# Wider table rows in DRAM, and the edge packing of the first tile spread over two later steps

### What does this kernel compute?

```python
def reference(x, adj, L0_gnn_W, L0_gnn_a, L1_gnn_a):
    ...
        Wh = h @ W
        a1, a2 = (a[:F_OUT, 0], a[F_OUT:, 0])
        e = (Wh @ a1)[:, None] + (Wh @ a2)[None, :]
        e = jax.nn.leaky_relu(e, negative_slope=ALPHA)
        scores = jnp.where(adj > 0, e, jnp.float32(NEG_INF))
        attention = jax.nn.softmax(scores, axis=1)
        h_prime = attention @ Wh
        return jax.nn.elu(h_prime)
    ...
        h_prime = attention @ h
        return jax.nn.relu(h_prime)
    h = jnp.maximum(_layernorm(x, axis=-1), 0.0)
    x = x + _L0_gnn_ref(h, adj, L0_gnn_W, L0_gnn_a)
    h = jnp.maximum(_layernorm(x, axis=-1), 0.0)
    x = x + _L1_gnn_ref(h, adj, L1_gnn_a)
    return x
```

### What does the change do?

In DRAM a row of either table has 66 columns in place of 65 (RG = D + 2), as it has in SBUF; so have the gathered rows. The tail of 56 tiles lies in DRAM with the 56 rows of one partition behind one another. Tile 0's first unit is packed in step 1, as before. Its other four units were packed in step 2, ahead of tile 1's; now units 1 and 2 are packed in step 2 behind tile 1's, and units 3 and 4 in step 3 behind tile 2's, and tile 0's index is made at the end of step 3. Tile 0 gets a values buffer of its own, and the columns of PSUM at which other tiles' edges are packed move from 64 to 128. The scores of the wide tile no longer share a condition with the wait for `s1_made`.

```diff
-FIRST_UNITS, LATER_UNITS = range(0, 1), range(1, len(HEAD_UNITS[0]))
...
+LATE_ORDER = [*range(TILES)]
+WIDE_UNITS = {2: [1, 2], 3: [3, 4]}
...
+def packs_of(n):
+    last = [(n - 1, u) for u in range(1 if n - 1 == WIDE else len(units_of(n - 1)))]
+    return last + [(WIDE, u) for u in WIDE_UNITS.get(n, [])]
+
+PACKED = {at: k + 1 for k, at in enumerate(at for n in range(1, TILES + 1) for at in packs_of(n))}
+INDEX_ORDER = [*range(1, max(WIDE_UNITS)), WIDE, *range(max(WIDE_UNITS), TILES)]
+INDEXED = {p: k + 1 for k, p in enumerate(INDEX_ORDER)}
...
-    RG = D + 1
+    RG = R
...
-        values = [sb(f"values{b}", [P, 3 * SLOTS], F16) for b in range(2)]
+        values = [sb(f"values{b}", [P, 3 * KMAX], F16) for b in range(2)]
+        wide_values = sb("wide_values", [P, 3 * SLOTS], F16)
...
-            at = 64 + 3 * c
+            at = (64 if tile.wide else 128) + 3 * c
...
-                    pool.wait_ge(indexed, w.back(2).p + 1)
+                    pool.wait_ge(indexed, INDEXED[w.back(2).id])
...
@@ others (VectorE) @@
-                if n <= HEAD:
-                    if t2 and t2.wide:
-                        yield from place_of(t2, LATER_UNITS)
-                    if t1:
-                        yield from first_of(t1)
-                        yield from place_of(t1, FIRST_UNITS if t1.wide else range(len(t1.units)))
+                if n <= HEAD and t1:
+                    yield from first_of(t1)
+                    yield from place_of(t1, [u for p, u in packs_of(n) if p == t1.p])
...
-                if n <= HEAD:
-                    if t2 and t2.wide:
-                        yield from index_of(t2)
-                    if t1 and not t1.wide:
-                        yield from index_of(t1)
+                if n <= HEAD and t1 and not t1.wide:
+                    yield from index_of(t1)
+                    if n in WIDE_UNITS:
+                        yield from place_of(Tile(WIDE), WIDE_UNITS[n])
+                    if n == max(WIDE_UNITS):
+                        yield from index_of(Tile(WIDE))
...
@@ step (TensorE) @@
-                if n <= HEAD:
-                    if t2 and t2.wide:
-                        pack_edges(t2, LATER_UNITS)
-                    if t1:
-                        starts(t1)
+                if t1 and n <= HEAD:
+                    starts(t1)
...
                 if t1 and n <= HEAD:
-                    pack_edges(t1, FIRST_UNITS if t1.wide else range(len(t1.units)))
+                    pack_edges(t1, [u for p, u in packs_of(n) if p == t1.p])
+                if n in WIDE_UNITS:
+                    if n > 2:
+                        pe.wait_ge(targeted, INDEXED[(n - 1) // 2 * 2])
+                    pack_edges(Tile(WIDE), WIDE_UNITS[n])
```

More of the change, by code:

```diff
@@ L198, in until @@
         return max(0, k + 1 - LATE + sum(k >= c for c in CATCH_UP))
-    return [Window(u) for u in range(until(s - 1), until(s))]
+    return [Window(u, LATE_ORDER) for u in range(until(s - 1), until(s))]
 def steps_until(lag):
@@ L242, in sem, with chunks_in @@
             return ctx.enter_context(nc.semaphore(name))
-        def chunks_in(part, parts, but=None):
-            return max(chunks_of(t) for t in range(NT) if t % parts == part and t != but)
+        def chunks_in(part, parts, orders, but=None):
+            return max(chunks_of(order[p]) for order in orders for p in range(part, NT, parts) if order[p] != but)
         def by_tile(ap, width=D):
@@ L298, in gat_kernel @@
         flag = sb("flag", [1, 1], I32)
-        rows = [sb(f"rows{r}", [P, chunks_in(r, ROWS) * RG]) for r in range(ROWS)]
+        rows = [sb(f"rows{r}", [P, chunks_in(r, ROWS, [LATE_ORDER]) * RG]) for r in range(ROWS)]
         masks = [sb(f"mask{k}", [P, SEG * P], BF16) for k in range(MASKS)]
@@ L304, in gat_kernel @@
         leaky = kept
-        scores = [sb(f"scores{r}", [P, chunks_in(r, RING, WIDE) * P]) for r in range(RING)]
+        scores = [sb(f"scores{r}", [P, chunks_in(r, RING, [LATE_ORDER, SECOND], WIDE) * P]) for r in range(RING)]
         top = sb("top", [P, 8])
@@ L477, in edges_at, with values_of @@
         def edges_at(tile, c, n=1):
-            at = 64 + 3 * c
+            at = (64 if tile.wide else 128) + 3 * c
             return (edges_ps, starts_ps)[tile.par][:, at:at + 3 * n]
+        def values_of(tile):
+            return wide_values if tile.wide else values[tile.par]
         def scores_of(tile):
@@ L1067, in take @@
                 n = cur.slots
-                triples = values[cur.par][:, 0:3 * n].rearrange("p (k v) -> p k v", v=3)
+                triples = values_of(cur)[:, 0:3 * n].rearrange("p (k v) -> p k v", v=3)
                 r_i = ranked[:, 0:n].bitcast(I32)
@@ L1079, in take @@
                 dve.sem_inc(counted, 1)
-                if cur.p >= 2:
-                    dve.wait_ge(edged, cur.unit - len(units_of(cur.p - 1)))
+                if cur.p >= 3:
+                    dve.wait_ge(edged, PACKED[cur.p - 2, 0])
                 c.inc(V.tensor_scalar(triples[:, :, 1], exponent[:, 0:n], 127.0 * WORDS, 0.0, ALU.subtract, ALU.max))
@@ L1091, in index_of @@
             def index_of(t):
-                dve.wait_ge(edged, t.unit + len(t.units))
+                dve.wait_ge(edged, PACKED[t.p, len(t.units) - 1])
                 n = t.chunks
@@ L1107, in first_of @@
                 yield
-                if cur.p >= 2:
-                    dve.wait_ge(indexed, cur.p - 1)
-                    dve.wait_ge(targeted, cur.p - 1)
+                if cur.p >= 3:
+                    dve.wait_ge(indexed, INDEXED[cur.p - 2])
+                    dve.wait_ge(targeted, INDEXED[cur.p - 2])
                 dve.wait_ge(firsts, cur.p + 1)
@@ L1116, in place_of @@
                     r, chunks = cur.units[u]
-                    if cur.unit + u >= 2:
-                        dve.wait_ge(edged, cur.unit + u - 1)
-                    V.tensor_scalar(place[(cur.unit + u) % 2][:, 0:8 * r + chunks * P],
+                    at = PACKED[cur.p, u]
+                    if at >= 3:
+                        dve.wait_ge(edged, at - 2)
+                    V.tensor_scalar(place[at % 2][:, 0:8 * r + chunks * P],
                                     edge_no[:, KMAX - 8 * r:KMAX + chunks * P],
@@ L1131, in make_mask @@
                     dve.wait_ge(L.s2_spread, g + 1 - MASKS)
-                dve.wait_ge(targeted, t.p + 1 if L.n == 0 else NT)
+                dve.wait_ge(targeted, INDEXED[t.id] if L.n == 0 else NT)
                 for c in range(n):
@@ L1270, in ahead @@
                 t1 = Window(n).back(1)
+                for w in late_of(n):
+                    if w.back(TOP) and len(w.back(TOP).segments) == 1:
+                        yield from score(L, w.back(TOP))
                 if t1:
@@ L1277, in ahead @@
                             make_mask(L, w.back(MASK), k)
-                    if w.back(TOP) and len(w.back(TOP).segments) == 1:
-                        yield from score(L, w.back(TOP))
                 if t1:
@@ L1286, in others @@
                 windows = late_of(n)
-                t1, t2 = Window(n).back(1), Window(n).back(2)
-                if n <= HEAD:
-                    if t2 and t2.wide:
-                        yield from place_of(t2, LATER_UNITS)
-                    if t1:
-                        yield from first_of(t1)
-                        yield from place_of(t1, FIRST_UNITS if t1.wide else range(len(t1.units)))
+                t1 = Window(n).back(1)
+                if n <= HEAD and t1:
+                    yield from first_of(t1)
+                    yield from place_of(t1, [u for p, u in packs_of(n) if p == t1.p])
                 for w in windows:
@@ L1308, in others @@
                             dve.wait_ge(first_table.summed, 1)
+                        if w.back(SCORE).p == 0:
                             dve.wait_ge(s1_made, 1)
@@ L1592, in starts @@
                 if t.p >= 2 and t.par == 0:
-                    pe.wait_ge(targeted, t.p)
+                    pe.wait_ge(targeted, INDEXED[t.p - 1])
                 nu = len(t.units)
@@ L1603, in pack_edges @@
                     slot, chunk = (sum(at[j] for at in t.units[:u]) for j in range(2))
-                    pe.wait_ge(placed, t.unit + (u + 1))
+                    pe.wait_ge(placed, PACKED[t.p, u])
                     for c in range(chunks):
@@ L1607, in pack_edges @@
                             src, v = 8 * r - k + c * P, 3 * (8 * slot + k)
-                            last = T.matmul(edges_at(t, chunk + c), place[(t.unit + u) % 2][:, src:src + P],
-                                            values[t.par][:, v:v + 3], start=(k == 0), stop=(k == 8 * r - 1))
+                            last = T.matmul(edges_at(t, chunk + c), place[PACKED[t.p, u] % 2][:, src:src + P],
+                                            values_of(t)[:, v:v + 3], start=(k == 0), stop=(k == 8 * r - 1))
                     last.then_inc(edged, 1)
@@ L1664, in step @@
                 L, B = layers[0], first_table
```

(2 more changed lines are left out.)

### Where does the old version spend its time?

How to read it: one execution, slowest core, us unless ns; L and a number is a source line. 1 busy time by engine, 2 the same in 40 slices (tenths; PEclk the granted TensorE clock), 3 DMA queues, 4 the chain that set the end, 5 groups by cost and what they waited for, 6 DMA issues and landing times.

```text
span 1242.7 us, 20885 instructions
## 1 busy us (share of the span) xinstructions
PE 725.0 (58%) x6221; PEld 484.9 (39%) x6221; DVE 653.2 (53%) x3962; ACT 700.3 (56%) x931; POOL 450.6 (36%) x608
## 2 busy tenths in 40 slices
PE   0755278778777777776777777766221001009886
PEld 0444146655433333443434334435111001009876
DVE  7752054356666666665666666657700000006998
ACT  4552056557888988887888888863200000007775
POOL 0032642023424242423334242426577777710000
PEclk9866587778889999877887998885555555558998
DMA  8599276579999999999999999940121111100000
GB/s 357 229 192 312 31 263 235 187 280 366 387 392 421 418 418 421 410 382 383 385 398 381 410 419 417 399 143 17 23 27 27 27 27 27 27 11 6 18 23 24
DMA packets 51125, 289.54 MB, mean 233 GB/s; under 512 B 27232, under 2 KB 29152, under 8 KB 34496
## 3 DMA queue, kind: packets, MB, share of 16 engines
q1 hardware_dynamic: 32096, 274.89, 54.8%
q0 software_dynamic: 10688, 11.14, 6.2%
q10 hardware_dynamic: 8224, 2.13, 2.3%
HBM read 281.76 MB, written 6.36 MB: 232 GB/s over the span
## 4 chain that ended last, share of the span: by engine, by line
PE 22%; DVE 20%; issue 15%; DMA 8%; another core or an unknown queue 7%; ACT 4%; ACTq 4%; POOL 2%; DVEq 1%; POOLq 0%
PE packed L1584 11%; DMA adj<-in_adj 7%; ACTq L453 4%; PE sum_ps L1653 3%; ACT signs L791 3%; PE s_ps L1628 2%; PE edges_ps L1608 2%; DVE found L1024 2%; PE starts_ps L1608 1%; DVE ranked L1063 1%; ACT scores L803 1%; DVE place L1120 1%; DVE probsT L1180 1%; DVE lower L1047 1%
## 5 line engine op out<-in xcount | busy, mean ns | idle before, releaser
L791 ACT ACTIVATE signs<-adj,minus_half 128x4096 bf16<-128x4096 int32 x128 | 473.7, 3701 | 101.0 <-issue 47.4
L1584 PE MATMUL packed<-signs,weights 128*128 128x512 bf16 x1024 | 300.5, 447 | 17.1 <-ACT signs L791 15.7
L628 POOL DMA_INDIRECT rows<-table,index_all x167 | 160.9, 963 | 128.8 <-issue 47.6
L638 POOL DMA_INDIRECT adj<-table,index_all x167 | 157.8, 945 | 60.2 <-issue 60.2
L1584 PEld LDWEIGHTS packed<-signs,weights 128*128 128x128 bf16 x1024 | 110.0, 112 | 160.3 <-issue 74.2
L670 POOL TENSOR_SCALAR pair_b<-pair_b 128x128 f32<-128x128 f32 x32 | 17.3, 541 | 329.0 <-ACT pair_b L832 329.0
L1024 DVE MAX8 found<-packed 128x8 f32<-128x256 f32 (+1 forms) x136 | 49.6, 408 | 149.5 <-PE packed L1584 148.5
L815 ACT ACTIVATE agg<-s_ps,s_slope 128x256 f32<-128x256 f32 (+3 forms) x72 | 36.2, 503 | 153.6 <-issue 94.7
L1653 PE MATMUL sum_ps<-rows,probsT 128*128 128x64 f32 x334 | 63.7, 334 | 81.2 <-DVE probsT L1180 81.2
L1653 PEld LDWEIGHTS sum_ps<-rows,probsT 128*128 128x128 f32 x334 | 54.4, 238 | 115.5 <-DVE probsT L1180 115.5
L1628 PE MATMUL s_ps<-identity,adj 128*128 128x128 f32 x226 | 52.3, 344 | 69.9 <-issue 50.7
(11 more groups left out here) (181 smaller groups left out, 1451.9 us busy)
## 6 DMA issues: line engine op xcount, KB each, us to landing
adj<-in_adj SPq DMA_DIRECT2D x128, 2048.0 KB
rows<-table,index_all POOLq DMA_INDIRECT x167
adj<-table,index_all POOLq DMA_INDIRECT x167
table<-table SPq DMA_DIRECT2D x32, 65.0 KB
out<-x_all SPq DMA_DIRECT2D x16, 128.0 KB
table<-table ACTq DMA_DIRECT2D x1, 1820.0 KB, 48.6
x_all<-in_x SPq DMA_DIRECT2D x1, 1792.0 KB, 7.7
table<-table ACTq DMA_DIRECT2D x1, 260.0 KB, 5.1
```

The source lines that it names most:

```text
L628: G.indirect_dma_start(chunk_rows(L, cur, c), None, table_d[L.n], bass.IndirectOffsetOnAxis(ap=col(index_all, cur.chunk + c), axis=0)).the ...
L638: G.indirect_dma_start(chunk_rows(L, s.tile, c), None, table_d[L.n], bass.IndirectOffsetOnAxis(ap=col(index_all, s.tile.chunk + c), axis=0 ...
L791: A.activation(signs[h][:, :], adj[cur.par][:, h * HALF:(h + 1) * HALF], ACT.Sign, bias=minus_half[:, :], accum_out=col(degree_all, 2 * cu ...
L1584: last = T.matmul(packed[cur.par][:, :], weights[:, bit * P:(bit + 1) * P], signs[h][:, b * WORDS:(b + 1) * WORDS], start=False, stop=(bit ...
```

### What were the times without the change?

| what | value |
|---|---|
| median of 3 runs (lowest, highest) | 1237.52 us (1236.24, 1247.28) |
| the profiled execution's own time | 1244.46 us |
| its span | 1242.7 us |
| mean granted TensorE clock, share of full speed | 0.768 |
| PE, DVE, ACT, POOL busy, share of the span | 58%, 53%, 56%, 36% |
| 64 to 113 us: PE, ACT, POOL busy; adj and table traffic | 29.32, 19.49, 10.03 us; 217 GB/s |
| 113 to 147 us: the same | 6.56, 3.32, 25.66 us (27 gathers); 150 GB/s |
| 260 to 555 us: the same | 216.45, 244.77, 100.25 us; 394 GB/s |
| 700 to 820 us: the same | 85.00, 102.79, 40.13 us; 400 GB/s |

### What did the forecast say?

The prediction took the first gather's wait for the table store, with TensorE's slowed packing, then adj's DMA load as bounds. 1237.5 - 12 - 6 = 1219.5 us; it predicted 1219 us, 1204 to 1231 us 8 times in 10.

### Did it help?

Change in run time: +1.0%.

The changed kernel takes 1251.33 us (median of 13 runs, 1244.06 to 1261.71) against 1237.52 us before. The ratio is 1.0105 with a 95% interval of 1.0074 to 1.0137: slower by 1%, where 1219 us was forecast. The profiled execution took 1255.3 us, its span is 1253.6 us, and its mean granted TensorE clock is 0.752 (before 0.768).

A forecast was written before the change was run, and what follows sets the result against it.

The forecast's parts named there:

- The load of adj keeps the DMA engines full up to 820 us: Later stage, up to 820 us: adj's load was said to fill the DMA engines, 94.7% of them on its queue.
- The store's 8224 packets nearly vanish, it lands near 75 us: First table's store: 66 columns make 56 tail rows one run, nearly removing packets worth 29 us of all 16 engines.
- The gather starts about when it did, since the index moves a step later: Tile 0's first gather: would wait for its index, ready when step 3 ends near 110 to 115 us, against 113.3 before.
- TensorE meets the gathers one step further on, worth 12 us: Early stage: tile 2's packing done ahead of the gathers, so TensorE is slowed about one step later; 12 us gained.
- Two rows in one packet save 9.4 us of DMA time, worth 6 us: Second stage, 21 stores: joined rows save 9.4 us of full DMA time, taken as 6 us since TensorE and ScalarE bound some steps.
- The rival on the slower side: Gather starts at 125 us or later, costing 12 us, no second-stage gain: 1249 us; slower by over 1% given 0.05.

### Why was the prediction wrong?

The main cause of the measured outcome is an instruction order on VectorE. The change moved the score of an older tile ahead of the place matrix (the one-hot matrix by which TensorE packs a tile's edges) in every step from the ninth on, and TensorE's packing waits for that matrix. Between 300 and 800 us the way from the start sums (the small matmuls ahead of the packing) to the first packing matmul took 1.73 us in 30 of 46 steps, in place of a mean of 1.22 us. With the old order put back in the changed kernel the time fell from 1251.33 us (1.0105 of the kernel before beside it) to 1234.08 us (0.9946). With the new order alone put into the kernel before it rose to 1256.62 us beside 1240.65 us. With the score moved only behind the place matrix, still ahead of the mask, the changed kernel took 1236.95 us beside 1237.81 us, so it is the place matrix that must not wait.

- **The step that failed: the sum left this term out.** The forecast had two gains, 12 us early and 6 us while adj streams in, and no cost. It read the hunk of the diff that moves the first tile's packing and passed over the lines that reorder VectorE's work in all later steps. A term of +0.5 us in most of some 50 steps on the path between two TensorE instructions was there to be priced: score and shift are rows of 0.42 and 0.15 us. What the forecast put at nothing measured +16.0 us (1256.62 beside 1240.65 us). The 0.28 us more that a step took in the mean come to 13 us over 47 steps; where the other 3 us arise is not shown.
- **The gains were too large as well.** With the order put back, the wide rows and the moved packing together gained 6.6 us (1234.08 beside 1240.65 us) where 18 us was forecast; that ratio of 0.9946 makes 1230.8 us of 1237.52 us, at the slow edge of the forecast's 1204 to 1231 us. The wide rows alone gained 14.7 us, the moved packing alone nothing (1243.48 us, 1.0017 with 0.9986 to 1.0048).
- **"The load of adj keeps the DMA engines full up to 820 us": right of the kernel before, but it protected nothing.** DMA share was 1.00 before and after between 300 and 820 us, and the traffic fell only from 400 to 395 GB/s. ScalarE's waits for adj, 26.3 us in total before, were gone after. They are no measure of a reserve: 13 us of longer path would have fitted into them, and yet the time rose; and with the packing alone moved they were down to 6.5 us at 1243.48 us. What follows the time better is all of ScalarE's idle time between 300 and 820 us: 79 us before, 90 us after, 86.5 us with the order alone, and 74 to 81 us in the four other kernels, all with the score behind the place matrix. A full DMA share did not protect the steps from a longer path on the engines.
- **TensorE's granted clock fell with it.** It was 0.83 in this stretch after 0.87 before, 0.85 with the order alone, and 0.88 in each of the four other kernels, all with the score behind the place matrix. The eight matmuls that make half of a tile's words take 1.9 us at 2.4 GHz, and up to 3.6 us at 1.2 GHz; 64 of 97 such groups took 1.9 us before and 58 of 96 after, and 6 and then 13 took 3.6 us. How much of the loss is this, and what was cause and what was effect between the idle gaps and the lower clock, no run separates.
- **"The store's 8224 packets nearly vanish, it lands near 75 us": right.** 1184 packets, and 8.0 us to landing in place of 48.6 us.
- **"The gather starts about when it did, since the index moves a step later": right, 113.41 us after 113.34 us.** The wide rows alone let it start at 94.67 us, at the index made in step 2, and that kernel took 1225.9 us beside 1240.65 us. With the index a step later as well, the gain was 6.6 us, though the intervals of the two kernels overlap.
- **"TensorE meets the gathers one step further on, worth 12 us": right in place, wrong in worth.** ScalarE was 9.8 us ahead at its 9th activation and 40.3 us at its 11th, but 2.0 us at its 13th and 0.3 us at its 14th. With tile 2 packed in time, its 6 gathers followed the other 27 at once, and 33 gathers held TensorE back to 159.9 us after 151.4 us (8.5 us, beside 6 x 1.25 = 7.5 us for six gathers). By my reading, which no run tests, the work that crawls beside the gathers and the gathers themselves add up: what is moved out of their way lets more of them in.
- **"Two rows in one packet save 9.4 us of DMA time, worth 6 us": the packets went, a gain is not shown.** From the 35th to the 128th signs activation it took 497.9 us before and 487.5 us with the wide rows alone, but 489.2 us with the moved packing alone, which keeps 65 columns. The difference between single profiles is as large as the gain looked for.
- **The rival on the slower side** saw the gather start at 125 us or later. That happened only with the packing moved and the rows left at 65 columns, 125.08 us, and no cost is shown, 1243.48 us beside 1240.65 us. The 1249 us named for that side lie near the measured 1251.33 us by luck: in the changed kernel the gather started at 113.41 us, and the loss came from elsewhere.

In the profiled executions the change was 1.1 us ahead at the 35th signs activation, 4.7 us behind at the 128th and 10.9 us behind at the end. So 6.2 us arise behind the start of the 128th and last signs activation. That stretch took from 414.4 to 420.6 us over the seven kernels in single profiles; which part of it is due to the order in the last steps is not settled.

### What carries over to other kernels?

Read every hunk of a diff for what it does to the order of instructions in the loop that runs most often; half a microsecond in most steps, on a path between two engines, outweighed a store that lands 40 us sooner once. When the first gather waits for a store, look at what it would wait for next: here the index stood ready at 96.3 us, so the faster store alone brought 14.7 us, and with the index moved later as well the start fell back to 116.0 us. Do not take a DMA share of 1.00, or the sum of one engine's waits for the load, for a reserve that hides a longer path on the other engines: here 26.3 us of such waits did not hide 13 us.

### What did the runs show of the hardware?

- While GpSimd issues indirect gathers back to back (one in 1.25 us, 128 rows each), TensorE's stream of small matmuls nearly stops: it starts at 41 in 1.32 us and falls to one in 2.8 us, with no wait on data in its rows. In all seven kernels a run of 19 to 33 gathers slows TensorE so, from a few microseconds after its first gather until 3 to 6 us after its last. Eight gathers in a row hardly did: with the rows alone widened, tile 1's gathers began at 123.56 us, and 16 of the word matmuls then ran in 4.84 us. Nor is it TensorE alone: with only VectorE's order changed, the packing of tile 2 was done at 127.4 us, yet VectorE read its index only at 154.76 us, after 39.60 us of idle time, and ScalarE's next activation came at 154.94 us. The gathers took 15.9% of the DMA engines and adj 31.8% between 113 and 147 us in the kernel before, so the bandwidth is not what runs out. What does, no run here tested.
- One reordering on VectorE, which doubled a wait of TensorE (0.55 to 1.06 us in the steps shown) in about two steps of three, was worth 1.3% of the whole kernel (0.7 to 1.8%): 1256.62 us beside 1240.65 us.
- The 260-byte packets had a queue of their own and still took time from the loads of adj, as both use the same 16 DMA engines. With the packing moved and VectorE's order as before, between 64 and 113 us, the table's queue took 62.0% of the engines at 65 columns and 13.2% at 66, and adj's queue moved 8.88 and 11.81 MB.
